# Moving value units between the seam of two stages and the tile's end, and a larger cap on filler in the first two tiles

## The diff under test

In every tile but a core's first, the second value unit moves from behind the seventh rotation to between the last normalization and the last transpose, in front of the query units. The other two then move up by one place, so that none stands between the key norms NK and the spread MB. The place at which the statistics of the tile after next are put in follows the value unit that it is named by. In the steps of a sequence's first two tiles the cap between scores and values' product is 6 in place of 4.

```diff
--- before.py
+++ after.py
@@ -102,15 +102,15 @@
         o += [("fold", 8), ("R", 7), ("fold", 9), ("NK",), ("fold", 10), ("MB",), ("fold", 11)]
         o += [("V", j) for j in range(4)] + [("fold", f) for f in range(12, 16)] + [("ceff",)]
     else:
-        o += [("V", 0), ("T2", 2), ("ap2", 3), ("T2", 3)]
+        o += [("V", 0), ("T2", 2), ("ap2", 3), ("V", 1), ("T2", 3)]
         o += [("QK", 0), ("QK", 1), ("R", 0), ("QK", 2), ("R", 1), ("QK", 3), ("R", 2), ("QK", 4), ("R", 3),
-              ("QK", 5), ("R", 4), ("NQ",), ("QK", 6), ("R", 5), ("QK", 7), ("R", 6), ("V", 1), ("R", 7), ("V", 2),
-              ("NK",), ("V", 3), ("MB",)]
+              ("QK", 5), ("R", 4), ("NQ",), ("QK", 6), ("R", 5), ("QK", 7), ("R", 6), ("V", 2), ("R", 7), ("V", 3),
+              ("NK",), ("MB",)]
     o = [(k[0], n) + k[1:] for k in o]
     if n == 0:
         o = [("st1", 0, j) for j in range(4)] + o + [("st1", 1, j) for j in range(4) if ns > 1]
     elif n + 1 < ns:
-        for j, before in enumerate([("QK", n, 2), ("QK", n, 4), ("QK", n, 6), ("V", n, 1)]):
+        for j, before in enumerate([("QK", n, 2), ("QK", n, 4), ("QK", n, 6), ("V", n, 2)]):
             o.insert(o.index(before), ("st1", n + 1, j))
     return o
 
@@ -217,7 +217,7 @@
         if c + 1 < 4 * n:
             o.append(("S", s, c + 1))
         if c % n >= 4 * t or c % n == 0:
-            take(upto, tensor=4)
+            take(upto, tensor=6 if t < 2 else 4)
         o.append(("PV", s, c))
         if c % n == n - 1:
             o.append(("end", s, c // n))
```

## The program it belongs to

```python
def ffn(x, weight, disha):              # pooled: sums of 16 slices of 64
    return einsum('bsd,od->bso', x, weight) + pooled(x) @ disha
def attn(x, ...):
    q, k, v = heads(split(x @ c_attn_w.T + c_attn_b))
    q_lat, k_lat, v_lat = q @ q2l_w.T + q2l_b, k @ kv2l_w.T + kv2l_b, v @ kv2l_w.T + kv2l_b
    q_lat, k_lat = rope(q_lat), rope(k_lat)
    att = einsum('bhql,bhkl->bhqk', q_lat @ wqk_w.T + wqk_b, k_lat) * 32 ** -0.5
    y_lat = softmax(where(causal, att, -inf)) @ v_lat
    return heads_joined(y_lat @ l2o_w.T + l2o_b) @ cproj_w.T + cproj_b
x = x + 0.5 * ffn(layernorm(x), ffn_weight, disha)
x = x + attn(layernorm(x), ...)
x = x + 0.5 * ffn(layernorm(x), ffn_weight, disha)
```

## The kernel as it stood

| | before |
|---|---|
| median of three runs | 2224.3 us |
| the profiled execution's own time | 2225.42 us |
| its span (slowest core) | 2223.9 us |
| TensorE busy | 1789.9 us (80%) |
| ScalarE busy | 1315.6 us (59%) |
| VectorE busy | 1180.2 us (53%) |
| GpSimd busy | 330.2 us (15%) |
| mean busy share of DMA engines | 21.2% and 5.9% on the two large queues |
| chain that ended last: PE, ACT, DVE, issue | 54%, 18%, 15%, 10% |

### Its profile

The page is one execution under the profiler, slowest core; times in us unless marked ns, Lnnn a source line. Parts: engine busy times, 40 slices in busy tenths (PEclk is TensorE's granted clock), DMA queues, the critical chain, the costliest instruction groups (busy, mean ns, idle before and its releaser), DMA issues.

```text
span 2223.9 us, 36782 instructions; the slowest of 8 cores (2216.3 to 2223.9 us)
## 1 busy us (share of the span) xinstructions
PE 1789.9 (80%) x13578; PEld 607.7 (27%) x13578; DVE 1180.2 (53%) x2038; ACT 1315.6 (59%) x985; POOL 330.2 (15%) x582
## 2 busy tenths in 40 slices
PE   3677788888887888888887788888887778887777
PEld 0222222223232222323222232222222222222222
DVE  5556555645545555545546655655555655543334
ACT  1233576766664565766664466676774455676772
POOL 1112121111112111111111221111111211010000
PEclk9788999999999999999999999999999989998999
DMA  8465121214123132314214132412414021111211
GB/s 232 133 208 157 53 53 55 60 66 130 39 81 86 62 78 89 77 53 105 77 57 110 53 77 74 103 53 77 105 43 124 34 76 53 48 39 39 76 36 60
DMA packets 65025, 179.62 MB, mean 81 GB/s; under 512 B 5970, under 2 KB 26706, under 8 KB 64852
## 3 DMA queue, kind: packets, MB, share of 16 engines
q1 hardware_dynamic: 47956, 160.50, 21.2%
q0 software_dynamic: 16896, 16.78, 5.9%
HBM read 126.92 MB, written 67.11 MB: 87 GB/s over the span
## 4 chain that ended last, share of the span: by engine, by line
PE 54%; ACT 18%; DVE 15%; issue 10%; DMA 1%; POOL 1%; DVEq 0%; SPq 0%; ACTq 0%; POOLq 0%
ACT PT L1039 16%; PE PS L578 9%; PE PS L631 8%; PE PS L648 7%; PE PS L555 7%; PE PS L674 6%; PE PS L622 4%; DVE bn L815 4%; PE PS L611 4%; PE PS L679 3%; DVE PT L918 2%; DVE ln_sb L833 2%; PE PS L567 1%; DVE w_sb L871 1%; PE PS L620 1%
## 5 line engine op out<-in xcount | busy, mean ns | idle before, releaser
L1039 ACT ACTIVATE PT<-PS,bexp 128x2048 bf16<-128x2048 f32 (+3 forms) x640 | 1094.0, 1709 | 592.9 <-PE PS L648 592.5
L648 PE MATMUL PS<-q_sb,k_sb 32*128 32x512 bf16 (+3 forms) x2560 | 237.8, 359 | 147.6 <-ACT PT L1039 146.0
L578 PE MATMUL PS<-lnT,wqk_w 128*128 128x512 bf16 x1024 | 288.1, 411 | 56.9 <-DVE w_sb L871 19.7
L674 PE MATMUL PS<-PT,v_sb 128*32 128x512 bf16 (+3 forms) x2560 | 241.3, 366 | 79.8 <-DVE PT L918 72.3
L555 PE MATMUL PS<-me_w,xT_sb 128*128 128x512 bf16 x1024 | 272.3, 394 | 23.4 <-DVE x_sb L842 15.5
L631 PE MATMUL PS<-me_w,lnT 128*128 128x512 bf16 x1024 | 269.4, 384 | 16.3 <-DVE x_sb L858 8.7
L815 DVE BATCH_NORM_STATS2 bn<-x_sb 128x6 f32<-128x512 f32 x384 | 244.5, 678 | 2.1
L679 PE MATMUL PS<-PT,consts_sb 128*32 128x512 bf16 (+3 forms) x2560 | 235.7, 357 | 0.0
L871 DVE SCALAR_TENSOR_TENSOR u_sb<-PS,bqk,cos_sb 128x512 bf16<-128x512 f32 x128 | 95.9, 749 | 254.6 <-PE PS L578 253.9
L858 DVE SCALAR_TENSOR_TENSOR x_sb<-PS,x_sb 128x512 f32<-128x512 f32 x128 | 88.4, 691 | 203.9 <-PE PS L631 191.8
L497 POOL TENSOR_SCALAR vv<-mv 128x1 f32<-128x1 f32 x192 | 40.6, 212 | 993.4 <-DVE mv L818 992.5
(11 more groups left out here) (87 smaller groups left out, 1551.7 us busy)
## 6 DMA issues: line engine op xcount, KB each, us to landing
x_sb<-x SPq DMA_DIRECT2D x64, 512.0 KB, 5.3
x_d<-x_sb SPq DMA_DIRECT2D x64, 512.0 KB, 2.9
x_sb<-x_d SPq DMA_DIRECT2D x64, 512.0 KB, 3.6
out<-x_sb SPq DMA_DIRECT2D x64, 512.0 KB, 2.7
xT_sb<-xT POOLq DMA_DIRECT2D x32, 512.0 KB, 10.5
x_sb<-w_attn SPq DMA_DIRECT2D x24, 512.0 KB, 6.0
x_sb<-ffnT SPq DMA_DIRECT2D x8, 512.0 KB, 17.3
x_sb<-cprojT SPq DMA_DIRECT2D x8, 512.0 KB, 7.1
```

Of the source, the lines that this page charges most:

```text
L578: mm = pe.matmul(bank(bk), wqk_w[:, 1024 * d + 128 * m:1024 * d + 128 * m + 128], lnT2_3[:, d, :], start=(d == 0), stop=(d == 7))
L648: mm = pe.matmul(PS[:, 512 * r + off:512 * r + 512], k_sb[32 * r:32 * r + 32, 2048 * kt + T * g + 128 * (c % 4): 2048 * kt + T * g + 128 * ...
L674: pe.matmul(PS[32 * r:32 * r + 32, 2048 + off:2560], v_sb[:, 2048 * kt + 512 * (c % 4) + 128 * g + 32 * r: 2048 * kt + 512 * (c % 4) + 128 ...
L1039: act.activation(PT4[:, e % 2, :, off:], PS3[:, 0:4, off:], AF.Exp, bias=bexp[:, b:b + 1]).then_inc(*K.up("act_done", ("exp", n, i)))
```

## Expected

TensorE was taken to set the pace, its idle time being what can be won. Seam -7.6 and -3, filler -8 and tile's end +9 gave about -10 us: 2215 us, range 2198 to 2231.

## Measured

New time over old: 0.9959, so close to no change.

| | before | after |
|---|---|---|
| median of all runs | 2223.9 us (6 runs) | 2215.6 us (6 runs) |
| mean of the runs compared | 2223.4 us (5 runs) | 2214.2 us (4 runs) |
| ratio, 95% interval | | 0.9959, 0.9943 to 0.9974 |
| span of the profiled execution, mean of eight cores | 2219.2 us | 2206.6 us |
| TensorE's waits for other engines, mean of eight cores | 427.9 us | 427.5 us |

The change makes the kernel 9.2 us (0.4%) faster. A time called measured is the median of all runs of a kernel, but ratios, intervals and differences between kernels compare the means of the executions that are left without those in which one die shows a clearly lower clock than the other (of the last experiment two of four, and no interval).

The account below looks back on a forecast made before the run.

Parts of the forecast that it names:

- the seam: Hole before last transpose and first query unit: value unit fills 1.9 us, 7.6 over four first tiles, other tiles perhaps 3.
- the filler: Two more matmuls (0.5 us) ahead of the values' product shorten mask waits: 16 us possible, half counted, 8 us gained.
- the tile's end: VectorE's chain between key norms and spread uncovered: 1.5 us lost per first tile, 0.3 in eleven others, 9 us.
- Idle time as the only currency: Whole kernel: TensorE sets the pace, busy for 80% of the span; what can be won is its idle time.

Follow-up runs that it names:

- the last experiment: Against the kernel before, only the second value unit moved, from between the last two rotations to the seam, leaving the last rotation bare: 2192.0 and 2192.4 us.
- norms bare: Against the kernel before: second value unit at the seam, last one between key norms and spread, none before the norms, cap 4: 2224.1 us, 1.0009.

## Afterwards

### Why the prediction was right, and why three of its terms were not

The forecast was 2215 us, 9 below the kernel before; 2215.6 us were measured, a gain of 9.2 us (0.9959, 0.9943 to 0.9974). The total was right by luck: the errors of its terms cancelled. The forecast added -10.6 us for the seam, -8 for the filler and +9 for the tile's end; the runs gave some -31, between nothing and +9, and some +17.

**The main cause.** The value unit moved to the seam between first feed-forward and queries makes the kernel faster; the new order of the tile's end takes more than half of that back, and the cap adds nothing. With that one unit moved alone, from between the last two rotations, the kernel took 2192.0 and 2192.4 us, some 31 us less than before. With the other two value units moved up as well, as in the change, and the cap left alone, it took 2210.5 us (0.9936): 17 us of the gain are gone. With the cap, the whole change, it took 2215.6 us.

**The seam: right in its mechanism, far too small.** The forecast let the unit fill 1.9 us of the hole in each of four first tiles and gave 3 us to all other tiles, 10.6 us in all. Two things were wrong in this term. First, it left out that the granted clock had dropped to 1.2 GHz behind that hole: the same four query matmuls took 1.86 us there and 1.02 us once TensorE was kept occupied by eight matmuls without use. These alone, at the first tiles' seams and with no work moved, made the kernel 3.5 us faster (0.9984, 0.9975 to 0.9994). The rows of the forecast held the sign already: four matmuls of 1.86 us beside four of 1.04. Second, it took the second tiles' seams for covered by units of an earlier tile. On the slowest core their waits before the last transpose were 0.91, 2.40, 2.40 and 6.66 us, and the clock deficit around their seams was 13.6 us, as large as the 12.2 us at the first tiles'; with the one unit moved it is 2.6 us, and 0.0 at the first tiles'. By the traces that unit shortened the first tiles' steps by 23.8 us (the matmuls without use did so by 9.6), the second tiles' by 9.3 and the others by 3.5. How much of the second tiles' share is the clock, and how much the work that fills the hole, was separated in no run; over the whole kernel the waits fell by 15.3 us and the deficit by 20.8 us. Moving a unit also shifts the turn of the two PSUM banks for the units that it passes; what part that has was not tested.

**The end: right in its mechanism, half as large as measured.** The forecast put 9 us on the uncovered chain of norms, maximum and diagonal, 6 us of it in the first tiles. The wait came as foreseen (1.1 to 13.5 us in the change), but the order of the end alone cost 18 to 20 us (2240.8 us, 1.0092), and 17 us beside the seam. With the end's order alone the traces have the first tiles' steps 7.6 us longer, the second tiles' 0.1 us and the third and fourth tiles' 7.0 us. So what failed here is the share of the later tiles: 0.3 us each were forecast, and the third and fourth lost about 1 us each. Why they did stays open; the clock deficit there grew by the same 7 us. Beside the seam it is the first tiles' share that was too small: 12.4 us longer, and 2.2 us each for the second and the later ones. In the first tiles the price is not the clock that falls behind the spread's hole. Eight matmuls in this hole held the clock up, and six matmuls behind it took 1.47 in place of 2.53 us, but the kernel took 2242.2 us, where the order alone took 2240.8: the next scores wait for the tile's first exponential, and they start 4.2 to 4.3 us behind the spread at either clock. What is left as the cause there is that the spread itself comes later, which no run tested by itself.

**The filler: wrong.** The forecast took half of 16 us of mask waits as gain. The cap alone gave 2224.7 us (1.0018, 0.9995 to 1.0040), with 70.1 us of mask waits left of 72.2. The step that failed is that half a microsecond more of filler before a product shortens its wait: the filler was dealt out there, and the waits stayed. Why they did was not tried.

**Idle time as the only currency: not enough.** The forecast summed idle time. In the change TensorE's waits are the same to 0.4 us (427.9 and 427.5), as 25 us less for normalized rows came back as other waits (16 us more for rotations, 12 us more for the spread), and the time fell with the clock deficit, by 11.5 us in the profiled executions. Over the timed runs that are compared, with the clocks listed for each core, the deficit was 88.4 us (17 runs of before) and 81.1 us (4 runs of after).

### What to carry to other kernels

Read the matmuls behind a hole as well as the hole: where the same instructions take nearly twice as long, the clock has fallen, and the hole can cost its length and the slow stretch behind it. Then ask what the next instruction behind the slow stretch waits for: at the seam, keeping the clock up gave 3.5 us back, and at the tile's end nothing, since the scores there waited for an exponential in any case. When a unit that covers a wait is moved elsewhere, time both places apart, as the gain at one and the loss at the other can be several times the net. With three bare waits and two units to cover them, try each: here, leaving the last rotation bare gave 2192 us, the spread 2210 us, the norms 2224 us.

### What was not expected of the hardware

- The sum of TensorE's waits says little of the time here: from 427.5 to 429.2 us of waits go with 2215.6 us (the change), 2223.9 us (before), 2224.1 us (norms bare) and 2240.8 us (the end's order alone). The deficits are 81.4, 92.9, 86.6 and 105.0 us.
- The clock fell also behind a wait of 1.89 us, at the tile's end (0.78 and 0.50 from 722 to 726 us), where busy stretches ahead of it were broken by waits of 0.90 and 0.51 us, and it held through 1.71 and 0.93 us at the seam.
- Taking a fall of the clock away at one place did not always shorten the run. With the hole at the end filled, the clock stayed up behind the spread and TensorE waited longer for the exponential; on core 5 it then fell behind that wait of 2.08 us (0.50 from 736 to 738 us), and over the whole kernel the deficit was as large as with the hole open (106.6 and 105.0 us).
